# Causal attention on one core: row maxima from q_hi and k_hi alone, in pairs of 64-row matmuls, and turned by transfers

## The chip, the cores and the metric

One core of a Trainium2 chip runs the whole kernel. The metric is the time of one execution on the device in microseconds (us), the median of three runs. The engines: TensorE (PE; PEld is its loading of weights), VectorE (DVE), ScalarE (ACT), GpSimd (POOL), and the Sync engine (SP), which here only issues transfers. Each has its own instruction stream, and they wait for each other on semaphores.

## The reference

A small language tower for token ids of shape (2, 2048): a token mixer of four layers, then attention, then a routed feed-forward layer. The change concerns the attention alone, 16 heads of 64 over 2048 positions and two sequences:

```python
latent_kv = x @ w_kv_down                  # (2, 2048, 256) @ (256, 128)
kv = latent_kv @ w_kv_up
k, v = (kv[..., :HD], kv[..., HD:])        # HD = 16 heads * 64
q = (x @ w_q).reshape(Bx, Tx, N_HEAD, HEAD_SIZE)
att = jnp.einsum('bqhd,bkhd->bhqk', q, k) * scale
att = jnp.where(causal, att, -jnp.inf)
att = jax.nn.softmax(att, axis=-1)
y = jnp.einsum('bhqk,bkhd->bqhd', att, v)
```

Everything is float32.

## The kernel before, in words

`build_attention` works on 32 **jobs**, one for each head of each sequence. T = 2048 positions are four blocks of QB = 512 queries and sixteen chunks of P = 128 keys. A job has NS = 40 **steps** (`STEPS`), one for each pair of a query block and a key chunk on or below the diagonal. All five engines run the same loop: `run` calls `job` once as a prologue, then four jobs a round (`HEADS_PER_ROUND`) in a loop of 7 rounds, then the last four. The order on each engine is the order in which `job` writes its steps; `weave` lays out beside the steps what prepares the next job.

Precision: a float32 number x is held as x_hi (rounded to the type that TensorE takes in one pass, `F32R`) and x_lo = x - x_hi. A score k.q is k_hi.q_hi + k_hi.q_lo + k_lo.q_hi. The head's 64 numbers fill half of the array's 128 rows, so two of these products go in one matmul (line 1339): `k_hh` holds k_hi in both halves of the partitions, `q_hl` q_hi in one half and q_lo in the other. The third product (line 1340) is `k_lo` against `q_hm`: in one half k_lo against q_hi; in the other half both are zero but for one row (`row`), in which `k_lo` holds ones and `q_hm` minus the maximum of each query. So the scores come out of TensorE with the maximum taken off, and ScalarE takes the exponential straight from PSUM (lines 1234, 1238).

In step s TensorE issues the scores of step s + 4 (`LAG`), then what `weave` lists, then the three value matmuls of step s (1351, 1352, 1354: v_lo.e_hi, v_hi.e_hi, v_hi.e_lo). ScalarE makes e and, in 16 of the 40 steps, e_hi; GpSimd makes e_hi in the other 24 (1145), after masking the diagonal block (1141), and e_lo in 16 (1128); VectorE makes e_lo in 24 (1319).

What prepares the next job, and what the change touches:

- **split** (one for each of 4 blocks of 512 columns, in steps 0 to 8): ScalarE rounds q into `q_hl` (1219) and k into both halves of `k_hh` (1220, 1221); VectorE writes q_lo (1282) and k_lo (1285, event `los`); GpSimd copies q_hi from `q_hl` to `q_hm` (1158, event `q_hi2`), after its roundings and splittings of that step.
- **max**: 40 `UNITS` (i, u), spread over the steps, about one in each. TensorE multiplies `q_hl` of 128 queries with up to 512 keys of `k_hh` (1412) into one of three PSUM banks `ps_max` (`MAX_RING`); VectorE takes the maximum of each query (1304, or 1300 with the causal mask) into `part_max`. Twenty-eight units have 512 columns, four each 384, 256 and 128. Ahead of the first unit of a block TensorE waits for `los` and `k_dup`; ahead of each unit for the bank's last read.
- **max_end** (after the last unit of each block): VectorE joins the parts to `minus_max` (1312).
- **turn** (two or more steps later): four matmuls of 128 columns with an identity (1423) turn `minus_max` from one number a partition to a row in the bank `ps_m`, which the projections of q, k and v use too; ScalarE copies the row into `q_hm` (1225).
- Sync stores each output block and its row of sums (1077, 1078) when ScalarE has copied them from PSUM, and loads the weights of the next pair of heads.

Of the kernel before, what the change touches and what calls it, by code (L numbers as in the profile page):

```python
# [852 lines left out]
def build_attention(nc, d, x_t, c_t, o_t, sums):  # L853
# [43 lines left out]
    with ExitStack() as ctx:  # L897
# [30 lines left out]
        minus_max = sb("at_minus_max", [P, NQT, VW], F32R)  # L928
        ident_f = sb("at_ident_f", [P, P])
        ident_r = sb("at_ident_r", [P, P], F32R)  # L930
# [23 lines left out]
        turned = steps("at_turned", NQB)  # L954
        turned_drained = steps("at_turned_drained", NQB)
# [3 lines left out]
        q_hi2 = steps("at_q_hi2", NQB)  # L959
# [50 lines left out]
        def weave(hh, rnd, runs, more):  # L1010

            at = {s: [] for s in range(NS)}
            if not more:
                return at
            if hh % 2 == 1:
                for n in range(NP):  # L1020
                    at[n + n // 2].append(("proj", n, n // 2 + n % 2 * NQB))
            first, after = 3 if hh % 2 == 1 else 1, NP + NP // 2
            for c in range(NQB):
                at[first - 1 + (3 if hh % 2 == 1 else 2) * c].append(("split", c, c))
            if projects_values(hh, rnd, runs):
                for c in range(NQB):
                    at[after + 1 + 2 * c].append(("v", c, c))
                    at[after + 2 + 2 * c].append(("v_split", c, c))

            last = NS - 2  # L1030
            for n, (i, u) in enumerate(UNITS):
                s = max(first + n * (last - first) // NU, first + 3 * (i // KPQ))
                at[s].append(("max", n, (i, u)))
                if i % KPQ == KPQ - 1 and u == i // KPQ:
                    at[s].append(("max_end", u, u))
                    at[max(s + 2, after + 2 * NQB + 1 + u)].append(("turn", u, u))
            return at
# [24 lines left out]
        def _(sp):  # L1062
# [8 lines left out]
            def store(g, hh, rnd):  # L1071
                b, h = hh // 2, hh % 2
                for qb in range(NQB):
                    cols = slice(b * T + qb * QB, b * T + (qb + 1) * QB)
                    i = qb % O_RING
                    sp.wait_ge(o_copied.sem, o_copied.done(g, qb + 1))
                    sp.dma_start(o_t[bass.ds(rnd * P + h * HD, HD), cols], o_sb[i][0:HD, :]).then_inc(o_stored[i], 16)
                    sp.dma_start(sums[bass.ds(rnd * 2 + h, 1), cols], o_sb[i][HD:HD + 1, :]).then_inc(o_stored[i], 16)

            for i in range(O_RING):  # L1080
                sp.sem_inc(o_stored[i], STORES)
            load_qk(0)
            load_v(0)
            with nc.Fori(0, PAIRS - 1, engines=(sp.engine,), hint_back_edge=True) as rnd:
                for hh in range(HEADS_PER_ROUND):

                    if hh == 1:
                        sp.wait_ge(v_full.sem, v_full.done(rnd * B + 1))
                        load_v(rnd + 1)
                    if hh == 2:  # L1090
                        sp.wait_ge(proj_full.sem, proj_full.done(rnd * B + 1))
                        load_qk(rnd + 1)
                    store(rnd * HEADS_PER_ROUND + hh, hh, rnd)
            for hh in range(HEADS_PER_ROUND):
                store((PAIRS - 1) * HEADS_PER_ROUND + hh, hh, PAIRS - 1)
# [4 lines left out]
        def _(pool):  # L1100
            start(pool, [q_hi2, e_masked, e_rounded_pool, e_split_pool, v_rounded])
            pool.memset(ident_f[:], 0.0).then_inc(zeroed, 1)
            pool.memset(mask_qk[:], 0.0).then_inc(zeroed, 1)
            pool.memset(zeros[:], 0.0).then_inc(zeroed, 1)
            pool.wait_ge(zeroed, 3)
            pool.affine_select(out=ident_f[:], in_=ident_f[:], compare_op=ALU.not_equal, fill=1.0, base=0,
                               pattern=[[-1, P]], channel_multiplier=1).then_inc(masks_set, 1)

# [4 lines left out]
            def job(g, hh, rnd, more, runs):  # L1113
# [3 lines left out]
                hi = slice(h * HD, h * HD + HD)  # L1117
                todo = weave(hh, rnd, runs, more)
                for s in range(NS):
# [27 lines left out]
                    for what, n, c in todo[s]:  # L1147
                        if what == "split":
# [11 lines left out]
                            pool.wait_ge(q_hi2.sem, q_hi2.done(g + 1, c + 1))  # L1160
# [12 lines left out]
        def _(act):  # L1173
            start(act, [proj_drained, v_drained, turned_drained, q_hi, k_hi, k_dup, e_ready, e_rounded_act, o_copied])
            act.wait_ge(masks_set, 3)
            act.wait_ge(zeroed, 3)
            act.activation(ident_r[:], ident_f[:], ACT.Copy).then_inc(constants, 1)
            for i in range(NQB):
                act.activation(minus_max[:, i * KPQ:(i + 1) * KPQ, :],
                               zeros[:, 0:KPQ * VW].rearrange("p (a b) -> p a b", a=KPQ),  # L1180
                               ACT.Copy).then_inc(constants, 1)
# [6 lines left out]
            def job(g, hh, rnd, more, runs):  # L1188
# [5 lines left out]
                row = (1 - hn) * HD  # L1194
# [55 lines left out]
        def _(dve):  # L1250
            start(dve, [los, max_read, max_step, e_split_dve, v_split])

            dve.wait_ge(zeroed, 3)
            dve.wait_ge(masks_set, 3)
            for h in range(2):
                other = slice((1 - h) * HD, (1 - h) * HD + HD)
                for c in range(NQB):
                    cs = slice(c * QB, (c + 1) * QB)
                    dve.tensor_copy(q_hm[h][other, cs], zeros[other, :]).then_inc(halves_zero, 1)
                    dve.tensor_copy(k_lo[h][other, cs], zeros[other, :]).then_inc(halves_zero, 1)  # L1260
            dve.wait_ge(halves_zero, 4 * NQB)
# [7 lines left out]
            def job(g, hh, rnd, more, runs):  # L1269
# [6 lines left out]
                for s in range(NS):  # L1276
                    for what, n, c in todo[s]:
# [28 lines left out]
                        elif what == "max_end":  # L1306
# [4 lines left out]
                            dve.wait_ge(turned.sem, turned.done(g, c + 1))  # L1311
                            dve.tensor_reduce(minus_max[:, ts, (1 - hn) * HD], part_max[:, ts, :], AX.X, ALU.max,
# [13 lines left out]
        def _(pe):  # L1326
            start(pe, [proj_full, v_full, turned, max_full, s_full, pv_done])
            def scores(g, s, h):
# [28 lines left out]
            def job(g, hh, rnd, more, runs):  # L1357
# [8 lines left out]
                for s in range(NS):  # L1366
# [3 lines left out]
                    for what, n, c in todo[s]:  # L1370
                        if what == "proj":
                            at = bn * T + (c % NQB) * QB
                            if n == 0:

                                pe.wait_ge(turned_drained.sem, turned_drained.done(g))
                                pe.wait_ge(w_qk_in, weights_in(rnd, hh, 32))
# [9 lines left out]
                        elif what == "v":  # L1386
                            at = bv * T + c * QB

                            if c == 0:
                                pe.wait_ge(w_v_in, weights_in(rnd, hh, 16))  # L1390
                                pe.wait_ge(turned_drained.sem, turned_drained.done(g))
# [6 lines left out]
                        elif what == "max":  # L1398
                            i, u = c
                            if n == 0 and not runs:  # L1400
                                pe.wait_ge(masks_set, 3)
                                pe.wait_ge(constants, 1 + NQB + 2 * B)
                                pe.wait_ge(halves_zero, 4 * NQB)
                                pe.wait_ge(rows_one, 2 * NQB)
                            if u == 0 and i % KPQ == 0:

                                pe.wait_ge(los.sem, los.done(g + 1, 2 * (i // KPQ + 1)))
                                pe.wait_ge(k_dup.sem, k_dup.done(g + 1, i // KPQ + 1))

                            pe.wait_ge(max_read.sem, max_read.done(g + 1, n + 1 - MAX_RING))  # L1410
                            w = min((i + 1) * P - u * QB, QB)
                            pe.matmul(ps_max[n % MAX_RING][:, 0:w], q_hl[hn][:, i * P:(i + 1) * P],  # L1412
                                      k_hh[hn][:, u * QB:u * QB + w], start=True, stop=True).then_inc(max_full.sem, 1)
                        elif what == "turn":

                            if c == 0:
                                pe.wait_ge(proj_drained.sem, proj_drained.done(j))
                                if projects_values(hh, rnd, runs):
                                    pe.wait_ge(v_drained.sem, v_drained.done(jv))
                            pe.wait_ge(turned_drained.sem, turned_drained.done(g + 1, c))  # L1420
                            pe.wait_ge(max_step.sem, max_step.done(g + 1, c + 1))
# [868 lines left out]
def build(nc, d, out):  # L2290
# [6 lines left out]
    o_t = nc.dram_tensor("attention_t", [HEADS_HD, TOKENS], F32, kind="Internal").ap()  # L2297
    x_rows = nc.dram_tensor("x_rows", [TOKENS, D + E], F32, kind="Internal").ap()
    mixer_semaphores = []
    build_token_mixer(nc, d, h_mixed, mixer_semaphores)  # L2300
    with ExitStack() as ctx:
# [3 lines left out]
        build_attention(nc, d, x_t, c_t, o_t, sums)  # L2305
# [81 lines left out]
```

## Time and profile before

| | us |
|---|---|
| median of 3 runs | 3459.49 (3457.32 to 3460.97) |
| the profiled execution | 3457.91 |
| its span, first to last instruction | 3456.2 |

| engine | busy, us | share of the span |
|---|---|---|
| TensorE, matmuls | 3061.2 | 89% |
| TensorE, weight loads | 2208.1 | 64% |
| VectorE | 2573.6 | 74% |
| GpSimd | 2125.5 | 61% |
| ScalarE | 1991.1 | 58% |

The page divides the span in 40 slices; attention fills those from about 950 to 2980 us, in which TensorE's digit is 9 (90% or more) throughout. Matmuls are pipelined: a row gives a matmul's start and modelled duration, and the next one starts before that duration is over. What a matmul costs in a stream is therefore read as the distance between starts. The chain that ended last is followed back only into the last stage, so it tells nothing of attention; there the stretches, waits and the timeline are read.

### The profile page before, as it was taken

The page shows a single profiled execution, that of the slowest core. Times are in us where ns is not written, and L with a number is a line of the kernel's source. Part 1 is how long each engine was busy: PE and PEld are TensorE (multiplying, and loading weights), DVE is VectorE, ACT ScalarE, POOL GpSimd, SP SyncE. Part 2 cuts the span into 40 slices and gives each one's busy share as a digit, 9 for nine tenths or more (in the row PEclk, how much of TensorE's full clock was granted, in tenths as well). Part 3 has the DMA queues.
Part 4 walks back from the last instruction along what each step waited for, and adds up shares of the span by engine and source line. Part 5 has one row for each costly group of instructions (what it writes and reads, how often), then busy time and mean ns, then how long its engine had stood idle before and what let it go on. Part 6 is the DMA issues. An engine that isn't in the chain of part 4 may idle for free. (4 is left out here: it accounts for less than half of the span.)

```text
span 3456.2 us, 58570 instructions
## 1 busy us (share of the span) xinstructions
PE 3061.2 (89%) x14262; PEld 2208.1 (64%) x14262; DVE 2573.6 (74%) x4834; ACT 1991.1 (58%) x3783; POOL 2125.5 (61%) x2649
## 2 busy tenths in 40 slices
PE   6999999998689999999999999999999999688297
PEld 4676777776356666666666666666666666466186
DVE  5888888887587787777777778778777777465654
ACT  4555555555356666667667666666666766300164
POOL 3565667565347777776777777777777777500154
PEclk9999999999889999999999999999999999899599
DMA  4000100000200000000000000000000000342244
GB/s 135 7 13 1 31 1 25 1 1 13 66 4 11 12 11 14 9 10 13 9 12 13 9 12 11 9 12 13 9 11 11 11 9 10 105 140 105 60 120 92
DMA packets 70833, 100.28 MB, mean 29 GB/s; under 512 B 16224, under 2 KB 48224, under 8 KB 70240
## 3 DMA queue, kind: packets, MB, share of 16 engines
q1 hardware_dynamic: 52320, 74.24, 7.2%
q0 software_dynamic: 7680, 12.72, 1.9%
q10 hardware_dynamic: 10496, 9.51, 0.8%
q8 instruction: 128, 2.10, 0.3%
q14 instruction: 209, 1.71, 0.2%
HBM read 62.50 MB, written 33.95 MB: 28 GB/s over the span
## 5 line engine op out<-in xcount | busy, mean ns | idle before, releaser
L1234 ACT ACTIVATE at_e<-at_ps_s 128x512 f32<-128x512 f32 (+3 forms) x1280 | 672.0, 530 | 409.2 <-PE at_ps_s L1340 387.5
L1128 POOL TENSOR_TENSOR at_e_lo<-at_e,at_e_hi 128x512 fp32r<-128x512 f32 x512 | 690.9, 1356 | 257.0 <-ACT at_e_hi L1238 204.1
L1304 DVE TENSOR_REDUCE at_part_max<-at_ps_max 128x1 f32<-128x512 f32 x768 | 520.0, 685 | 142.3 <-PE at_ps_max L1412 136.8
L1412 PE MATMUL at_ps_max<-at_k_hh,at_q_hl 128*128 128x512 f32 (+3 forms) x1280 | 502.6, 409 | 69.8 <-DVE at_k_lo L1285 38.3
L1319 DVE TENSOR_TENSOR at_e_lo<-at_e,at_e_hi 128x512 fp32r<-128x512 f32 (+3 forms) x768 | 511.5, 667 | 70.8 <-POOL at_e_hi L1145 67.4
L1145 POOL TENSOR_SCALAR at_e_hi<-at_e 128x512 fp32r<-128x512 f32 (+3 forms) x768 | 474.5, 618 | 145.3 <-POOL at_e L1141 97.3
L1339 PE MATMUL at_ps_s<-at_q_hl,at_k_hh 128*128 128x512 f32 (+3 forms) x1280 | 478.8, 374 | 41.3 <-ACT at_e_hi L1238 21.6
L1351 PE MATMUL at_ps_o<-at_e_hi,at_v_lo 128*66 128x512 f32 (+3 forms) x1280 | 473.5, 370 | 0.5 <-POOL at_e_hi L1145 0.5
L1354 PE MATMUL at_ps_o<-at_e_lo,at_v_hi 128*66 128x512 f32 (+3 forms) x1280 | 464.1, 363 | 9.9 <-DVE at_e_lo L1319 8.7
L1340 PE MATMUL at_ps_s<-at_q_hm,at_k_lo 128*128 128x512 f32 (+3 forms) x1280 | 469.5, 367 | 0.0
L1352 PE MATMUL at_ps_o<-at_e_hi,at_v_hi 128*66 128x512 f32 (+3 forms) x1280 | 461.4, 360 | 0.0
L470 DVE SCALAR_TENSOR_TENSOR tm_u<-tm_xin,tm_conv_w,tm_u 128x512 f32<-128x512 f32 x384 | 392.9, 1043 | 58.0 <-ACT tm_xin L350 48.9
L1412 PEld LDWEIGHTS at_ps_max<-at_k_hh,at_q_hl 128*128 128x128 f32 x1280 | 241.7, 191 | 172.5 <-issue 78.8
L1339 PEld LDWEIGHTS at_ps_s<-at_q_hl,at_k_hh 128*128 128x128 f32 x1280 | 242.7, 190 | 153.7 <-ACT at_e_hi L1238 35.0
L1300 DVE CUSTOM_DVE_ANT_0 at_ps_max<-at_ps_max,at_mask_qk 128x128 f32<-128x128 f32 (+3 forms) x512 | 252.9, 494 | 100.2 <-PE at_ps_max L1412 92.5
L1238 ACT ACTIVATE at_e_hi<-at_ps_s 128x512 fp32r<-128x512 f32 x512 | 303.7, 593 | 0.0
L1340 PEld LDWEIGHTS at_ps_s<-at_q_hm,at_k_lo 128*128 128x128 f32 x1280 | 242.8, 190 | 37.8
L324 POOL TENSOR_TENSOR tm_u<-tm_u,tm_gate 128x512 f32<-128x512 f32 x128 | 174.0, 1392 | 125.4 <-DVE tm_u L536 125.4
L1354 PEld LDWEIGHTS at_ps_o<-at_e_lo,at_v_hi 128*66 128x66 f32 x1280 | 175.7, 137 | 108.4 <-DVE at_e_lo L1319 19.6
L1141 POOL TENSOR_SCALAR_AFFINE_SELECT at_e<-at_e 128x128 f32<-128x128 f32 x512 | 184.5, 360 | 95.7 <-ACT at_e L1234 48.8
L1352 PEld LDWEIGHTS at_ps_o<-at_e_hi,at_v_hi 128*66 128x66 f32 x1280 | 175.7, 137 | 92.7 <-issue 9.3
L653 PE MATMUL tm_ring_d<-tm_w_out,tm_u 128*128 128x256 f32 x1024 | 227.2, 379 | 1.6 <-POOL tm_u L324 1.5
(248 smaller groups left out, 5918.9 us busy)
## 6 DMA issues: line engine op xcount, KB each, us to landing
attention_t<-at_o_sb SPq DMA_DIRECT2D x128, 128.0 KB
ro_o_slab<-attention_t SPq DMA_DIRECT2D x8, 2048.0 KB, 11.1
ex_w_up<-in_w_up SPq DMA_DIRECT2D x8, 768.0 KB, 4.2
ex_w_dn<-in_w_dn SPq DMA_DIRECT2D x8, 768.0 KB, 5.8
tm_done<-in_w_in SPq DMA_DIRECT2D x8, 512.0 KB, 4.8
h_mixed<-tm_done SPq DMA_DIRECT2D x8, 512.0 KB, 2.8
la_rows<-h_mixed SPq DMA_DIRECT2D x8, 512.0 KB, 4.6
ro_rows<-h_mixed SPq DMA_DIRECT2D x8, 512.0 KB, 5.2
```

Of the source, the lines that this page charges most:

```text
L470: dve.scalar_tensor_tensor(out=acc, in0=xin[:, c, j:j + BLK], scalar=conv_w[:, l, c, j:j + 1], in1=acc, op0=ALU.mult, op1=ALU.add).then_in ...
L1128: pool.tensor_tensor(e_lo[sn % E_RING][:, off:], e[sn % E_RING][:, off:], e_hi[sn % E_RING][:, off:].bitcast(F32), ALU.subtract).then_inc( ...
L1145: pool.tensor_scalar(e_hi[sn % E_RING][:, off:], e[sn % E_RING][:, off:], 1.0, 1.0, ALU.mult, ALU.mult).then_inc(e_rounded_pool.sem, 1)
L1234: act.activation(e[sn % E_RING][:, off:], ps_s[sn % S_RING][:, off:], ACT.Exp, scale=SCALE).then_inc(e_ready.sem, 1)
L1304: dve.tensor_reduce(part_max[:, i, u:u + 1], ps_max[n % MAX_RING][:, 0:w], AX.X, ALU.max).then_inc(max_read.sem, 1)
L1319: dve.tensor_tensor(e_lo[sn % E_RING][:, off:], e[sn % E_RING][:, off:], e_hi[sn % E_RING][:, off:].bitcast(F32), ALU.subtract).then_inc(e ...
L1339: pe.matmul(out[:, off:], k_hh[h][:, keys], q_hl[h][:, queries], start=True, stop=False)
L1340: pe.matmul(out[:, off:], k_lo[h][:, keys], q_hm[h][:, queries], start=False, stop=True).then_inc(s_full.sem, 1)
L1351: pe.matmul(out[:, off:], v_lo[b][:, kc, h, :], e_hi[i][:, off:], start=(kc == 0), stop=False)
L1352: pe.matmul(out[:, off:], v_hi[b][:, kc, h, :], e_hi[i][:, off:], start=False, stop=False)
L1354: pe.matmul(out[:, off:], v_hi[b][:, kc, h, :], e_lo[i][:, off:], start=False, stop=(s in ENDS)).then_inc(pv_done.sem, 1)
L1412: pe.matmul(ps_max[n % MAX_RING][:, 0:w], q_hl[hn][:, i * P:(i + 1) * P], k_hh[hn][:, u * QB:u * QB + w], start=True, stop=True).then_inc( ...
```

## The change

1. **One set of maxima for a product less.** The maximum matmuls take `q_hm` instead of `q_hl`, with 64 rows: q_hi.k_hi alone. GpSimd now copies q_hi into both halves of `q_hm`, so both halves of the array can do it: unit n uses the lower 64 rows if n is even, the upper if odd. Both units of a pair are issued at the place of the odd one, one behind the other, into different banks. TensorE waits ahead of a block's first unit for GpSimd's two copies instead of VectorE's `los`; `los` is now waited for ahead of the scores. In the scores the other half of `q_hm` meets the zeros of `k_lo`, so the product is the same.
2. **The turn is by transfers.** TensorE's four matmuls, ScalarE's copy and their events go, with the identity. `minus_max` shrinks to one column for each tile. Sync, at the place of max_end, waits for VectorE's maxima of the block and for the last value matmul of the job before, sends the block's 512 numbers to a row in DRAM (`max_row`), waits for that, and fetches the row into `q_hm`. Sync's program now goes through the steps as the others do, with turns and stores in their order.
3. Semaphores, constants and the zeroing of `q_hm` follow.

The diff, cut to that:

```diff
         def _(sp):
+            def turn(g, hh, c):
+                hn, cs = (hh + 1) % 2, slice(c * QB, (c + 1) * QB)
+                row = (1 - hn) * HD
+                sp.wait_ge(max_step.sem, max_step.done(g + 1, c + 1))
+                sp.wait_ge(pv_done.sem, pv_done.done(g - 1))
+                sp.dma_start(max_row[0, cs].rearrange("(t p) -> p t", p=P),
+                             minus_max[:, c * KPQ:(c + 1) * KPQ].bitcast(F32),
+                             allow_slow_non_contiguous=True).then_inc(max_out[c].sem, 16)
+                sp.wait_ge(max_out[c].sem, max_out[c].done(g + 1))
+                sp.dma_start(q_hm[hn][row:row + 1, cs].bitcast(F32), max_row[:, cs]).then_inc(turned[c].sem, 16)
+            def job(g, hh, rnd, more, runs):
...
+                todo = weave(hh, rnd, runs, more)
+                for s in range(NS):
+                    for what, n, c in todo[s]:
+                        if what == "max_end":
+                            turn(g, hh, c)
+                    if runs and s in ENDS:
+                        store(g, hh, rnd, ENDS.index(s))
...
         def _(pool):
                             pool.tensor_scalar(q_hm[h][hi, cs], q_hl[h][hi, cs].bitcast(F32), 1.0, 1.0, ALU.mult,
                                                ALU.mult).then_inc(q_hi2.sem, 1)
-                            pool.wait_ge(q_hi2.sem, q_hi2.done(g + 1, c + 1))
+                            pool.tensor_scalar(q_hm[h][other, cs], q_hl[h][hi, cs].bitcast(F32), 1.0, 1.0, ALU.mult,
+                                               ALU.mult).then_inc(q_hi2.sem, 1)
+                            pool.wait_ge(q_hi2.sem, q_hi2.done(g + 1, 2 * (c + 1)))
...
         def _(act):
-                        elif what == "turn":
-                            cs = slice(c * QB, (c + 1) * QB)
-                            act.wait_ge(turned.sem, turned.done(g + 1, c + 1))
-                            act.activation(q_hm[hn][row:row + 1, cs], ps_m[row:row + 1, :],
-                                           ACT.Copy).then_inc(turned_drained.sem, 1)
...
         def _(pe):
                 if kc == 0:
-                    pe.wait_ge(turned_drained.sem, turned_drained.done(g, qb + 1))
-                    pe.wait_ge(q_hi2.sem, q_hi2.done(g, qb + 1))
+                    pe.wait_ge(turned[qb].sem, turned[qb].done(g))
+                    pe.wait_ge(los.sem, los.done(g, 2 * (qb + 1)))
+                    pe.wait_ge(q_hi2.sem, q_hi2.done(g, 2 * (qb + 1)))
...
                             if u == 0 and i % KPQ == 0:
-                                pe.wait_ge(los.sem, los.done(g + 1, 2 * (i // KPQ + 1)))
+                                pe.wait_ge(q_hi2.sem, q_hi2.done(g + 1, 2 * (i // KPQ + 1)))
                                 pe.wait_ge(k_dup.sem, k_dup.done(g + 1, i // KPQ + 1))
-                            pe.wait_ge(max_read.sem, max_read.done(g + 1, n + 1 - MAX_RING))
-                            w = min((i + 1) * P - u * QB, QB)
-                            pe.matmul(ps_max[n % MAX_RING][:, 0:w], q_hl[hn][:, i * P:(i + 1) * P],
-                                      k_hh[hn][:, u * QB:u * QB + w], start=True, stop=True).then_inc(max_full.sem, 1)
-                        elif what == "turn":
...
-                            for t in range(KPQ):
-                                mm = pe.matmul(ps_m[0:VW, t * P:(t + 1) * P], minus_max[:, c * KPQ + t, :],
-                                               ident_r[:], start=True, stop=True)
-                            mm.then_inc(turned.sem, 1)
+                            if n % 2 == 1:
+                                pe.wait_ge(max_read.sem, max_read.done(g + 1, n + 1 - MAX_RING))
+                                for m in (n - 1, n):
+                                    i, u = UNITS[m]
+                                    half = slice(m % 2 * HD, m % 2 * HD + HD)
+                                    w = min((i + 1) * P - u * QB, QB)
+                                    pe.matmul(ps_max[m % MAX_RING][:, 0:w], q_hm[hn][half, i * P:(i + 1) * P],
+                                              k_hh[hn][half, u * QB:u * QB + w], start=True,
+                                              stop=True).then_inc(max_full.sem, 1)
```

## Rows read from the trace of the kernel before

**Rows 1.** The page's part 1: busy time and share of the span by engine.
```profile
PE 3061.2 (89%) x14262; PEld 2208.1 (64%) x14262; DVE 2573.6 (74%) x4834; ACT 1991.1 (58%) x3783; POOL 2125.5 (61%) x2649
```

**Rows 2.** Stretches: us, busy us by engine, TensorE's clock, DMA share.
```profile
1485.00:1980.00 495.00, 461.62 (x2244) 324.53 (x2243) 379.39 (x745) 334.49 (x647) 360.63 (x491) 0.99 0.05 11
```

**Rows 3.** By tile at_ps_s: ns min/median/max, first and last start in us.
```profile
L1339 PE MATMUL at_ps_s<-at_q_hl,at_k_hh x1280: 220/393/713, 990.9 to 2973.2; 128*128 128x512 f32 x128, 128*128 128x384 f32 x19, 128*128 128x128 f32 x19, 128*128 128x256 f32 x17
```

**Rows 4.** Timeline, TensorE from 1531 us: start, us, operation, weights' rows*columns.
```profile
1531.63 0.39 PE L1412 MATMUL at_ps_max<-at_k_hh,at_q_hl 128*128 128x512 f32 x1
1531.87 0.39 PE L1351 MATMUL at_ps_o<-at_e_hi,at_v_lo 128*66 128x512 f32 x1
1532.10 0.39 PE L1352 MATMUL at_ps_o<-at_e_hi,at_v_hi 128*66 128x512 f32 x1
```

**Rows 5.** Waits of TensorE's matmuls, 990 to 2975 us: total, times, longest.
```profile
PE at_ps_max L1412 <- DVE at_k_lo L1285: 37.8, 41, 2.2
...
PE at_ps_max L1412 <- DVE at_part_max L1304: 21.2, 37, 1.5
...
PE at_ps_m L1423 <- DVE at_minus_max L1312: 13.4, 17, 1.1
...
PE at_ps_s L1339 <- ACT at_q_hm L1225: 3.6, 6, 0.7
```

**Rows 6.** Timeline, all engines from 1500 us: a load, short matmuls, a start.
```profile
1502.48 0.19 PEld L1412 LDWEIGHTS at_ps_max<-at_k_hh,at_q_hl 128*128 128x128 f32 x1
...
1503.00 0.22 PE L1352 MATMUL at_ps_o<-at_e_hi,at_v_hi 128*66 128x128 f32 x1
...
1503.06 0.22 PE L1354 MATMUL at_ps_o<-at_e_lo,at_v_hi 128*66 128x128 f32 x1
...
1503.59 0.50 PE L1339 MATMUL at_ps_s<-at_q_hl,at_k_hh 128*128 128x512 f32 x1 [0.30 <-ACT at_e L1234]
...
1503.92 0.40 PE L1340 MATMUL at_ps_s<-at_q_hm,at_k_lo 128*128 128x512 f32 x1
```

**Rows 7.** Timeline, TensorE from 1532.5 us: four turn matmuls, the next.
```profile
1533.02 0.41 PE L1423 MATMUL at_ps_m<-at_ident_r,at_minus_max 128*66 128x128 f32 x4
1533.27 0.44 PE L1412 MATMUL at_ps_max<-at_k_hh,at_q_hl 128*128 128x512 f32 x1
```

**Rows 8.** DMA: a queue's packets and share; an issue's KB, us to landing.
```profile
q1 hardware_dynamic: 52320, 74.24, 7.2%
...
ro_o_slab<-attention_t SPq DMA_DIRECT2D x8, 2048.0 KB, 11.1
```

**Rows 9.** Timeline, GpSimd's copies of q_hi, two jobs, blocks 0 and 1.
```profile
1443.01 0.61 POOL L1158 TENSOR_SCALAR at_q_hm<-at_q_hl 64x512 fp32r<-64x512 f32 x1 [0.29 <-POOL at_e_hi L1145]
...
1449.21 0.74 POOL L1158 TENSOR_SCALAR at_q_hm<-at_q_hl 64x512 fp32r<-64x512 f32 x1 [0.27 <-POOL at_e_hi L1145]
...
1499.00 0.62 POOL L1158 TENSOR_SCALAR at_q_hm<-at_q_hl 64x512 fp32r<-64x512 f32 x1 [0.85 <-POOL at_e_hi L1145]
...
1505.00 0.62 POOL L1158 TENSOR_SCALAR at_q_hm<-at_q_hl 64x512 fp32r<-64x512 f32 x1 [0.27 <-POOL at_e_hi L1145]
```

**Rows 10.** Timeline, TensorE's first maxima of the same blocks.
```profile
1442.32 0.50 PE L1412 MATMUL at_ps_max<-at_k_hh,at_q_hl 128*128 128x128 f32 x2 [0.44 <-DVE at_k_lo L1285]
...
1447.97 0.73 PE L1412 MATMUL at_ps_max<-at_k_hh,at_q_hl 128*128 128x512 f32 x1
...
1500.38 0.49 PE L1412 MATMUL at_ps_max<-at_k_hh,at_q_hl 128*128 128x128 f32 x2 [1.70 <-DVE at_k_lo L1285]
...
1504.48 0.50 PE L1412 MATMUL at_ps_max<-at_k_hh,at_q_hl 128*128 128x512 f32 x1 [0.16 <-DVE at_k_lo L1285]
```

**Rows 11.** Groups of instructions: VectorE's reads: count, busy us, mean ns.
```profile
L1304 DVE TENSOR_REDUCE at_part_max<-at_ps_max 128x1 f32<-128x512 f32 x768 | 520.0, 685 | 142.3 <-PE at_ps_max L1412 136.8
```

More of the change, by code:

```diff
@@ L952, in build_attention @@
         v_split = steps("at_v_split", NQB)
-        turned = steps("at_turned", NQB)
-        turned_drained = steps("at_turned_drained", NQB)
+        max_out = [steps(f"at_max_out{c}", 16) for c in range(NQB)]
+        turned = [steps(f"at_turned{c}", 16) for c in range(NQB)]
         k_dup = steps("at_k_dup", NQB)
@@ L958, in build_attention @@
         q_hi = steps("at_q_hi", NQB)
-        q_hi2 = steps("at_q_hi2", NQB)
+        q_hi2 = steps("at_q_hi2", 2 * NQB)
         los = steps("at_los", 2 * NQB)
@@ L1035, in weave @@
                     at[s].append(("max_end", u, u))
-                    at[max(s + 2, after + 2 * NQB + 1 + u)].append(("turn", u, u))
             return at
@@ L1069, in load_v, with store @@
                 sp.dma_start(w_v[:], d["w_v"][bass.ds(pair, 1)].rearrange("a p n -> (a p) n")).then_inc(w_v_in, 16)
-            def store(g, hh, rnd):
+            def store(g, hh, rnd, qb):
                 b, h = hh // 2, hh % 2
[L1073 to L1078, printed above, removed]
+                cols = slice(b * T + qb * QB, b * T + (qb + 1) * QB)
+                i = qb % O_RING
+                sp.wait_ge(o_copied.sem, o_copied.done(g, qb + 1))
+                sp.dma_start(o_t[bass.ds(rnd * P + h * HD, HD), cols], o_sb[i][0:HD, :]).then_inc(o_stored[i], 16)
+                sp.dma_start(sums[bass.ds(rnd * 2 + h, 1), cols], o_sb[i][HD:HD + 1, :]).then_inc(o_stored[i], 16)
@@ new lines, in job @@
+            def job(g, hh, rnd, more, runs):
+                if runs and hh == 1 and more and not isinstance(rnd, int):
+                    sp.wait_ge(v_full.sem, v_full.done(rnd * B + 1))
+                    load_v(rnd + 1)
+                if runs and hh == 2 and more and not isinstance(rnd, int):
+                    sp.wait_ge(proj_full.sem, proj_full.done(rnd * B + 1))
+                    load_qk(rnd + 1)
+                todo = weave(hh, rnd, runs, more)
[5 more added lines that the diff above has]
+                        store(g, hh, rnd, ENDS.index(s))
@@ L1080, in _ @@
             for i in range(O_RING):
                 sp.sem_inc(o_stored[i], STORES)
+            for ev in max_out + turned:
+                sp.sem_inc(ev.sem, ev.start)
             load_qk(0)
             load_v(0)
[L1084 to L1093, printed above, removed]
@@ L1094, in _ @@
-            for hh in range(HEADS_PER_ROUND):
-                store((PAIRS - 1) * HEADS_PER_ROUND + hh, hh, PAIRS - 1)
+            run(sp, job)
             for i in range(O_RING):
@@ L1101, in _ @@
             start(pool, [q_hi2, e_masked, e_rounded_pool, e_split_pool, v_rounded])
-            pool.memset(ident_f[:], 0.0).then_inc(zeroed, 1)
             pool.memset(mask_qk[:], 0.0).then_inc(zeroed, 1)
             pool.memset(zeros[:], 0.0).then_inc(zeroed, 1)
-            pool.wait_ge(zeroed, 3)
-            pool.affine_select(out=ident_f[:], in_=ident_f[:], compare_op=ALU.not_equal, fill=1.0, base=0,
-                               pattern=[[-1, P]], channel_multiplier=1).then_inc(masks_set, 1)
+            pool.wait_ge(zeroed, 2)
             pool.affine_select(out=mask_qk[:, QB - P:], in_=mask_qk[:, QB - P:], compare_op=ALU.is_ge, fill=MASKED,
@@ L1117, in job @@
                 hi = slice(h * HD, h * HD + HD)
+                other = slice((1 - h) * HD, (1 - h) * HD + HD)
                 todo = weave(hh, rnd, runs, more)
@@ L1173, in _ @@
         def _(act):
[L1174 to L1181, printed above, removed]
+            start(act, [proj_drained, v_drained, q_hi, k_hi, k_dup, e_ready, e_rounded_act, o_copied])
+            act.wait_ge(masks_set, 2)
+            act.wait_ge(zeroed, 2)
             for b in range(B):
@@ L1251, in _ @@
             start(dve, [los, max_read, max_step, e_split_dve, v_split])
-            dve.wait_ge(zeroed, 3)
-            dve.wait_ge(masks_set, 3)
+            dve.wait_ge(zeroed, 2)
+            dve.wait_ge(masks_set, 2)
             for h in range(2):
@@ L1258, in _ @@
                     cs = slice(c * QB, (c + 1) * QB)
-                    dve.tensor_copy(q_hm[h][other, cs], zeros[other, :]).then_inc(halves_zero, 1)
                     dve.tensor_copy(k_lo[h][other, cs], zeros[other, :]).then_inc(halves_zero, 1)
-            dve.wait_ge(halves_zero, 4 * NQB)
+            dve.wait_ge(halves_zero, 2 * NQB)
             for h in range(2):
@@ L1326, in _ @@
         def _(pe):
-            start(pe, [proj_full, v_full, turned, max_full, s_full, pv_done])
+            start(pe, [proj_full, v_full, max_full, s_full, pv_done])
             def scores(g, s, h):
@@ L1373, in job @@
                             if n == 0:
-                                pe.wait_ge(turned_drained.sem, turned_drained.done(g))
+                                if runs:
+                                    pe.wait_ge(v_drained.sem, v_drained.done(rnd * B + (hh - 1) // 2 + 1))
                                 pe.wait_ge(w_qk_in, weights_in(rnd, hh, 32))
@@ L2297, in build @@
     o_t = nc.dram_tensor("attention_t", [HEADS_HD, TOKENS], F32, kind="Internal").ap()
+    max_row = nc.dram_tensor("attention_max_row", [1, TOKENS // d["x"].shape[1]], F32, kind="Internal").ap()
     x_rows = nc.dram_tensor("x_rows", [TOKENS, D + E], F32, kind="Internal").ap()
```

26 lines of the change are left out of this document (8 added, 18 removed).

## The prediction, made before the changed kernel ran

> **What bounds the kernel now.** I first read the page's shares: TensorE 89% of the span, VectorE 74%, GpSimd 61%, ScalarE 58% [rows 1]. The change touches only attention, so the next view is the table of stretches of that stage: TensorE is busy 461.62 of 495 us (93%), VectorE 379, GpSimd 361, ScalarE 334, and the granted clock is at its upper level (0.99, that is 2.4 GHz) [rows 2]. The stage runs 32 jobs of 40 steps; its first score matmul starts at 990.9 us and its last at 2973.2 [rows 3], so a job takes 1982/32 = 61.9 us and a step 1.55 us. Busy per job: TensorE 57.7 us, VectorE 47.3, GpSimd 45, ScalarE 42 (the stretches' figures over eight jobs). TensorE binds, with others close behind. The timeline of a quiet stretch shows how: 512-column matmuls begin every 0.23 us without a gap [rows 4], each with its weights loaded under the one before, as the load at 1502.48 under the matmul of that time [rows 6]. TensorE's list of waits has eight lines of over 3 us, from 37.8 to 3.6, that add up to only 128 us in the stage; the largest are 37.8 for the low half of k ahead of a block's first maximum and 21.2 for a bank of the maxima, and 13.4 are for the reduced maxima [rows 5]. So what TensorE is spared or given counts nearly in full, and the next engine is some 10 us a job away.
>
> **Part 1, fewer columns.** The 40 maximum matmuls of a job are 28 of 512 columns and 4 each of 384, 256 and 128. A 512-column one begins 0.23 us before the next matmul [rows 4], a 128-column one 0.06 [rows 6], and so by columns 0.17 and 0.12 for the two between: 28 x 0.23 + 4 x 0.35 = 7.8 us a job. The change pairs neighbours; if both of a pair stream together, it costs the wider: 19 x 0.23 + 0.12 = 4.5 us. That would spare 3.3 us a job, **-107 us** in all. If they don't stream together, it spares nothing.
>
> **Part 2, the turn leaves TensorE and ScalarE.** Sixteen matmuls a job go. The four of a block take 0.25 us from their start to the next matmul [rows 7], 1 us a job, 32 us; the wait for the reduced maxima, 13.4 us, goes from TensorE with them [rows 5]. **-45 us**, of which I count 40, as what was late there is partly late a moment later. ScalarE is spared the 128 writes of one row each; it isn't the bound, I count nothing. In their place the Sync queue waits for the maxima (and for the previous job's last value matmul, long past by then), sends 512 numbers of 4 bytes to DRAM, waits, and fetches a 2 KB row. Behind these waits stand only the output stores and the two weight loads. Price: the trace has no transfer in 4-byte pieces. The queue that carries most has 52320 packets in 7.2% of 16 engines' span [rows 8], 76 ns each, so 512 pieces are 2.4 us on 16 engines. The slowest kind of whole transfer near attention, 2 MB, lands in 11.1 us [rows 8]. So a turn of two transfers is 5 us, if each takes its packets' time, to 22 us. Blocks of maxima end in steps 3 to 5, 11 to 12, 22 to 23 and 37, and the scores that need them are issued in steps 36, 40, 48 and 60: the shortest lead is 23 steps, 35 us. The stores wait up to a turn longer, and a store's buffer is wanted again 12 steps (18 us) or more later. Cover holds, **0 us**; without it each late turn would cost TensorE its excess over 35 us.
>
> **Part 3, another engine opens the maxima.** Before, a block's first maximum waited for VectorE's low half of k. Now it waits for GpSimd to have written q_hi twice, behind GpSimd's own rounding and splitting of the exponentials. One copy is 0.61 to 0.74 us, and in one job GpSimd ends its one copy of block 0 at 1443.62 and of block 1 at 1449.95; TensorE's maxima began at 1442.32 and 1447.97 [rows 9, 10]. With 0.7 us for the second copy that is 2.0 and 2.7 us of new waiting. In the next job: 1499.62 against 1500.38 (nothing) and 1505.62 against 1504.48 (1.8 us) [rows 9, 10]. Blocks 2 and 3 are written 5 steps or more before use (steps 3 to 8 against 11 to 24), and cost nothing. So 6.5 us in two jobs, 104 us over 32, at most; since the other engines catch up meanwhile and TensorE's later waits on them shrink, I take two thirds, **+70 us**, bounds +30 and +104. GpSimd's busy time goes from 45 to 48 us a job, still under TensorE's.
>
> **Part 4, maxima in twos.** VectorE meets the even maximum at its old place but gets it a step later, and behind it on VectorE stands the split of an exponential three steps ahead of its use. From one pair to the next VectorE has about two reads of 0.685 us [rows 11] and one or two splits; its busy share of 77% [rows 2] makes 2.4 us in two steps of 3.1. It keeps up with about a step of slack: 0 to +30 us, I take **+10**. The wait for the banks asks only for the read of the previous pair's first.
>
> **Part 5, changing between 128-row and 64-row matmuls.** This is 2 changes a pair, 640 pairs, 1280 changes, and the trace has no row of one: each matmul of the stage is shown with 128 rows (the 128 ahead of the star) [rows 4, 6]. The lower bound is nothing: 128-column and 66-column weights alternate at the usual 0.23 us [rows 4]. The upper bound is an array that has to run empty and start again. A 512-column matmul is shown 0.40 us long [rows 6] at a pitch of 0.23 [rows 4], so running empty is 0.17 us. A matmul that starts after a wait, its weights not loaded ahead, is 0.33 us ahead of the next instead of 0.23 [rows 6], so starting costs 0.10. That is 0.27 a change; in the pair the second half may further start 0.10 late, as its weights come second. So 0 to 0.64 us a pair, 0 to +410 us. Emptying alone is 0.34 a pair, +218. I take 0.48, halfway between emptying alone and the full price, **+307 us**. My reason to stand on this side: all overlap in [rows 4] is between matmuls and loads of one shape of rows, and each pair is wedged between full matmuls, so no run of equal shape ever gets longer than two.
>
> The page "TensorEngine Tiling (Array Packing)" of the Trainium skill says under Key Properties that changing the tiling mode, unlike changing the tile, drains the TensorE. No run here shows it yet. [...]
>
> **The sum**, against the profiled execution's 3457.9 us (its span 3456.2; the median of the runs is 3459.5): -107 - 40 + 70 + 10 + 307 = +240. Where TensorE gets slower, its waits on others shrink: of the 128 us of [rows 5] 37.8 and 13.4 are already counted, of the 77 left I take off 70. **+170 us: 3628 us.** With emptying alone it is 240 - 89 - 70, 3539 us; with the full 0.64 a pair 240 + 103 - 70, 3731.
>
> **The rivals.**
> Rival 1, changes of shape are free (or nearly). Part 5 falls away and TensorE's 107 us are real. Then -107 - 40 + 70 + 10 = -67, and as TensorE has 5 us a job less to do, GpSimd (48) and VectorE (47) stand in its way more: some 30 us of new waits. About 3420 us, 3350 to 3460 by the bounds. For it: [rows 4] shows no cost at changes of the columns. It is the one clear way to a faster kernel.
> The page "TensorE: Matmul & The Clock Gate" of the skill (Part 3, packing small matmuls) says that matmuls in different row groups run at the same time, starting some 4 ns apart. That bears on Part 1 and is of this rival's side; no row here shows two matmuls at once.
> Rival 2, changes are free but the two don't run together: the packing doesn't do what it says. -40 + 70 + 10 = +40, about 3500 us.
> Rival 3, changes are free and the pairs do overlap, but GpSimd's two copies are paid in full and push its splits late, so that GpSimd sets the pace from the start of each job: +104 for Part 3, +30 for Part 4 and 50 us of new waits against -147: +37, 3495 us. It decides from about 4.5 us of new waiting a job.
> Rival 4, a turn takes over 35 us. Each would then hold the scores: 5 us over, in 32 jobs, is +160 on rival 1's time. Against it: [rows 8].
>
> **Chances.** Changes cost as forecast (0.34 to 0.64 a pair): 0.50. Something between, up to 0.3 a pair: 0.10, 3430 to 3540. Rival 1: 0.27. Rival 2: 0.05. Rival 3: 0.06. Rival 4: 0.02. The range, 3390 to 3700, leaves out the best of rival 1 and the dearest changes. Faster by over 0.2% (7 us, about what a measurement can tell): 0.28, nearly all of it rival 1. Within 0.2%: 0.05. Slower: 0.67.
>
> **What would show it.** Part 5: in the timeline the first 64-row matmul begins over 0.3 us after the last score matmul instead of 0.23, and the value matmul behind the pair likewise; a pair from that score matmul to the value matmul takes 0.8 to 1.1 us; by rival 1 it takes 0.46. Part 1: the two starts of a pair are closer than 0.1 us (rival 2: 0.23). Part 2: no line for the turn on TensorE and ScalarE, the Sync queue's waits still end early, no wait of the scores on a transfer. Part 3: waits of the maxima on GpSimd's q_hm of 1 to 3.3 us a job in place of the 37.8 us on k's low half. Part 4: VectorE's wait for TensorE's maxima grows, TensorE's for VectorE's splits stays under 30 us. I am wrong if the clock falls in the stage, if changes are free, or if TensorE's waits on GpSimd exceed 104 us.

## The result, and the profile after

The changed kernel takes 3669.3 us (median of 4, 3667.1 to 3672.5) against 3458.6 before: ratio 1.060, 95% interval 1.059 to 1.062. The forecast was 3628 us in a range of 3390 to 3700. The profiled execution, 3667.1 us, is read here. The page's head and its part 1, busy time by engine, of the changed kernel; they answer to [rows 1]:

```profile
span 3665.1 us, 57305 instructions
...
PE 3186.9 (87%) x13750; PEld 2089.1 (57%) x13750; DVE 2635.7 (72%) x4826; ACT 1930.8 (53%) x3650; POOL 2258.9 (62%) x2775
```

TensorE has 512 matmuls fewer and is busy 126 us longer. The next two views of the changed kernel run from its first score matmul to its last. The stretch (length, busy us by engine in the order of the page, TensorE's clock, DMA share, as in [rows 2]):

```profile
997.30:3178.90 2181.60, 1971.22 (x8469) 1180.71 (x8467) 1573.17 (x2938) 1285.01 (x2470) 1584.23 (x2094) 0.95 0.06 10
```

The first three lines of TensorE's waits (us in total, times, longest, as in [rows 5]):

```profile
PE at_ps_max L1419 <- POOL at_q_hm L1171: 81.3, 31, 2.9
PE at_ps_o L1353 <- POOL at_q_hm L1171: 50.4, 25, 2.5
PE at_ps_o L1356 <- DVE at_e_lo L1320: 34.8, 28, 2.2
```

The stage went from 1982 us [rows 3] to 2182. The 37.8 us of waits for k's low half have become 131.7 us for GpSimd's copies (the second line is the wait of block 1: TensorE waits at the place of the even unit, the pair goes out a step later at the odd one, and between them stand value matmuls that don't need the copies), and the mean granted clock fell from 0.99 to 0.95. The timeline of TensorE around a pair, as in [rows 4] (x2 is the pair, in one line):

```profile
1609.28 0.39 PE L1341 MATMUL at_ps_s<-at_q_hl,at_k_hh 128*128 128x512 f32 x1
1609.51 0.39 PE L1342 MATMUL at_ps_s<-at_q_hm,at_k_lo 128*128 128x512 f32 x1
1609.83 0.50 PE L1419 MATMUL at_ps_max<-at_k_hh,at_q_hm 64*128 64x512 f32 x2
1610.26 0.44 PE L1353 MATMUL at_ps_o<-at_e_hi,at_v_lo 128*66 128x512 f32 x1
1610.54 0.40 PE L1354 MATMUL at_ps_o<-at_e_hi,at_v_hi 128*66 128x512 f32 x1
1610.77 0.40 PE L1356 MATMUL at_ps_o<-at_e_lo,at_v_hi 128*66 128x512 f32 x1
```

The two of a pair start 3 ns apart in the trace and stream together. But the pair starts 0.32 us after the last score matmul instead of 0.23 [rows 4], the value matmul 0.43 after the pair, and the one behind it 0.28: 0.09 + 0.20 + 0.05 = 0.34 us for the two changes of shape. Over all pairs between a score and a value matmul at the 2.4 GHz level the median is the same, 0.34.

The timeline of the changed kernel from 1497 us, TensorE's matmuls and one weight load (PEld): a stall, in the brackets of the first line, and what follows it:

```profile
1497.04 0.39 PE L1419 MATMUL at_ps_max<-at_k_hh,at_q_hm 64*128 64x128 f32 x2 [2.65 <-POOL at_q_hm L1171]
...
1497.61 0.74 PE L1341 MATMUL at_ps_s<-at_q_hl,at_k_hh 128*128 128x512 f32 x1
...
1498.14 0.63 PE L1342 MATMUL at_ps_s<-at_q_hm,at_k_lo 128*128 128x512 f32 x1
1498.15 0.76 PEld L1387 LDWEIGHTS at_ps_m<-c_t,at_w_k 128*128 128x128 f32 x2
1498.57 1.91 PE L1387 MATMUL at_ps_m<-c_t,at_w_k 128*128 128x512 f32 x2
```

TensorE stood still for 2.65 us, and then 512 columns take 0.43 us (1498.14 to 1498.57): the 1.2 GHz level. The clock's records in the trace hold 52 such falls in the stage, 227 us at that level, against 6 and 23 us before. All 52 come just after TensorE stood still: 49 after one wait of 1.5 to 2.9 us, 3 after two or three that make 1.6 to 2.6. The reverse doesn't hold: of 66 waits of 1.5 us and more in this stage 17 have no fall right behind them, nine of these 2.4 to 2.8 us long.

**The account used below.** From the starts of TensorE's matmuls in this stage I add up, for each kernel: the usual distances to the next matmul (columns at 2.4 GHz + 18 ns; for projections, turns and changes of shape the lower quartile of the same two neighbours), what the 1.2 GHz level adds, and the rest, which is waiting.

| kernel | stage | usual distances | waiting | low clock | falls |
|---|---|---|---|---|---|
| before | 1982 | 1705 | 267 | 10 | 6 |
| changed | 2182 | 1810 | 277 | 94 | 52 |
| turn by transfer alone | 1967 | 1675 | 265 | 27 | 18 |
| full rows in pairs | 2097 | 1675 | 360 | 62 | 43 |
| copies on ScalarE | 2061 | 1777 | 245 | 39 | 22 |
| both of these | 1996 | 1675 | 273 | 48 | 28 |
| 64 rows one by one | 2318 | 2066 | 179 | 73 | 27 |
| filler matmuls | 2150 | 1884 | 234 | 31 | 18 |
| transfers, earlier maxima | 1954 | 1675 | 262 | 18 | 10 |
| earlier maxima alone | 1972 | 1705 | 264 | 3 | 1 |

The quartiles are rough to some 30 us between kernels with different neighbours; the stage and the low clock are not. One such error is known: a wait that recurs at one place counts as a usual distance. The changed kernel and the one with copies on ScalarE have the same matmuls, but their usual distances differ by 33 us. That is one place, between a projection of q and a job's first pair, 15 times 3.24 us in the changed kernel and 1.09 in the other. So some 32 of the changed kernel's 1810 us are waiting for GpSimd: 1778 and 309 are nearer. The rows of the two other kernels that have both 64-row matmuls and GpSimd's copies hold the like.

### The profile page after: what moved, and what is told of

Read it like the earlier page. It is cut to its first block and busy times, and to the rows that moved or that the text cites. A ratio compares the mean times of both kernels' runs of the same rounds, so it can differ in the third digit from the quotient of the medians.

```text
span 3665.1 us, 57305 instructions
## 1 busy us (share of the span) xinstructions
PE 3186.9 (87%) x13750; PEld 2089.1 (57%) x13750; DVE 2635.7 (72%) x4826; ACT 1930.8 (53%) x3650; POOL 2258.9 (62%) x2775
## 5 line engine op out<-in xcount | busy, mean ns | idle before, releaser
L1139 POOL TENSOR_TENSOR at_e_lo<-at_e,at_e_hi 128x512 fp32r<-128x512 f32 x512 | 721.8, 1420 | 220.5 <-ACT at_e_hi L1240 166.6
L1320 DVE TENSOR_TENSOR at_e_lo<-at_e,at_e_hi 128x512 fp32r<-128x512 f32 (+3 forms) x768 | 568.8, 746 | 62.1 <-POOL at_e_hi L1156 59.4
L1353 PE MATMUL at_ps_o<-at_e_hi,at_v_lo 128*66 128x512 f32 (+3 forms) x1280 | 536.1, 419 | 63.5 <-POOL at_q_hm L1171 50.4
L1156 POOL TENSOR_SCALAR at_e_hi<-at_e 128x512 fp32r<-128x512 f32 (+3 forms) x768 | 451.7, 588 | 145.4 <-POOL at_e L1152 96.0
L1356 PE MATMUL at_ps_o<-at_e_lo,at_v_hi 128*66 128x512 f32 (+3 forms) x1280 | 479.5, 375 | 35.3 <-DVE at_e_lo L1320 34.8
L1354 PE MATMUL at_ps_o<-at_e_hi,at_v_hi 128*66 128x512 f32 (+3 forms) x1280 | 475.2, 371 | 0.0
L1419 PE MATMUL at_ps_max<-at_k_hh,at_q_hm 64*128 64x512 f32 (+3 forms) x1280 | 332.2, 484 | 101.0 <-POOL at_q_hm L1171 81.3
L1353 PEld LDWEIGHTS at_ps_o<-at_e_hi,at_v_lo 128*66 128x66 f32 x1280 | 178.6, 140 | 271.7 <-issue 206.2
L1152 POOL TENSOR_SCALAR_AFFINE_SELECT at_e<-at_e 128x128 f32<-128x128 f32 x512 | 210.3, 411 | 198.3 <-ACT at_e L1236 146.7
L1419 PEld LDWEIGHTS at_ps_max<-at_k_hh,at_q_hm 64*128 64x128 f32 x1280 | 125.6, 193 | 341.1 <-issue 235.7
```

The lines of the kernel that those rows point to most:

```text
L1139: pool.tensor_tensor(e_lo[sn % E_RING][:, off:], e[sn % E_RING][:, off:], e_hi[sn % E_RING][:, off:].bitcast(F32), ALU.subtract).then_inc( ...
L1156: pool.tensor_scalar(e_hi[sn % E_RING][:, off:], e[sn % E_RING][:, off:], 1.0, 1.0, ALU.mult, ALU.mult).then_inc(e_rounded_pool.sem, 1)
L1320: dve.tensor_tensor(e_lo[sn % E_RING][:, off:], e[sn % E_RING][:, off:], e_hi[sn % E_RING][:, off:].bitcast(F32), ALU.subtract).then_inc(e ...
L1353: pe.matmul(out[:, off:], v_lo[b][:, kc, h, :], e_hi[i][:, off:], start=(kc == 0), stop=False)
L1354: pe.matmul(out[:, off:], v_hi[b][:, kc, h, :], e_hi[i][:, off:], start=False, stop=False)
L1356: pe.matmul(out[:, off:], v_hi[b][:, kc, h, :], e_lo[i][:, off:], start=False, stop=(s in ENDS)).then_inc(pv_done.sem, 1)
```

## The experiments

**Turn by transfer alone.** The kernel before with the Sync queue's turn; maxima as they were.

```diff
-  if n % 2 == 1: for m in (n - 1, n): matmul(..., q_hm[hn][half, ...], k_hh[hn][half, ...])
+  matmul(ps_max[n % MAX_RING][:, 0:w], q_hl[hn][:, ...], k_hh[hn][:, ...])   # waits for los
```

> The kernel before with only the turn changed: the maxima are turned by the two transfers; the maximum matmuls stay 128 rows of q_hl, one by one, behind VectorE's los. My theory: the turn is hidden on the Sync queue and TensorE is spared 32 us of matmuls and 13 us of waiting, so 3458 - 40 = 3418 us (3405 to 3435). Rival 1, what TensorE is spared returns as waits on ScalarE and VectorE: 3450 to 3460. Rival 2, the transfers are late for the scores: over 3470, with waits of the scores on a transfer.

Measured 3444.5 us, ratio 0.996 (0.994 to 0.997): a gain, 15 us where I gave 40. The usual distances fell by 30 us, as the 32 of the removed matmuls. The 13 us of waiting came back elsewhere, and the clock took 17, in 12 more falls. The first two lines of TensorE's waits in this kernel's stage:

```profile
PE at_ps_max L1412 <- DVE at_part_max L1304: 46.1, 35, 2.9
PE at_ps_max L1412 <- DVE at_k_lo L1285: 44.2, 34, 2.7
```

They were 21.2 and 37.8 [rows 5]. So this is between my figure and rival 1. TensorE has no wait on a transfer in this stage. How long the first one of a turn takes, the one in 4-byte pieces, is in the changed kernel's DMA issues (times issued, KB each, median us from issue to landing):

```profile
attention_max_row<-at_minus_max SPq DMA_DIRECT2D x128, 2.0 KB, 8.2
```

It landed after 8.2 us, well under the lead of 35. The trace has no landing of the second one; that it is in time is read from TensorE, which never waits for it.

**Copies on ScalarE.**

```diff
-  pool.tensor_scalar(q_hm[h][hi, cs], ...); pool.tensor_scalar(q_hm[h][other, cs], ...)
+  act.activation(q_hm[hn][hi, cs], q_raw[hi, cs], ACT.Copy); act.activation(q_hm[hn][other, cs], q_raw[hi, cs], ACT.Copy)
```

> The changed kernel, but ScalarE writes both halves of q_hm straight from q_raw, and GpSimd has no copy left. My theory: TensorE's 132 us of waits on GpSimd's copies and most of the 227 us at the 1.2 GHz level behind them go, some 95 us each in time: 3470 to 3530 us, with fewer than 15 falls of the clock in the stage (52 in the changed kernel). Rival, the clock falls because 64-row matmuls do less, whatever the waits: the falls stay near 50 and the time is 3560 to 3600. Rival, the waits only move to ScalarE's copies: 3640 or more.

3549.9 us (one execution), 119 less, 20 us over the slow end of my range. The falls went from 52 to 22, more than the 15 I gave, but with the same 64-row matmuls, which speaks against the rival that these cause them. Part of the waiting moved to ScalarE, which now makes 8 more copies a job. The first three lines of TensorE's waits:

```profile
PE at_ps_s L1335 <- ACT at_e L1230: 57.6, 48, 1.9
PE at_ps_s L1335 <- ACT at_e_hi L1234: 32.1, 30, 1.8
PE at_ps_max L1413 <- ACT at_k_hh L1222: 27.9, 27, 1.8
```

**Full rows in pairs.**

```diff
-  half = slice(m % 2 * HD, m % 2 * HD + HD); matmul(..., q_hm[hn][half, ...], k_hh[hn][half, ...])
+  matmul(..., q_hm[hn][:, ...], k_hh[hn][:, ...])        # k_lo's row: 0.5 instead of 1.0
```

> The changed kernel with the same waits, pairs and places, but each maximum matmul takes all 128 rows: both halves hold q_hi and k_hi, so it gives twice the product, and the row of ones in k_lo holds 0.5 instead, so the scores come out the same. No change of shape is left (0 for 1280), and the two of a pair can't stream together. My theory, as read in the changed kernel's timeline: a pair loses 0.34 us of changes and gains 0.17 to 0.23 of streaming, so 3669 - 218 + 107 = 3560 us (3530 to 3590), the waits on GpSimd staying at 110 to 150 us. Rival, the changes of shape cost nothing and the whole loss is GpSimd's: the time rises by the streaming, to 3720 to 3780.

3580.6 us (one execution), 89 less, in the range; the rival's sign is wrong. The 89 are no clean price of the pairs: by the table (with 1778 for 1810) the usual distances fell by 103 us and the low clock by 32, and 51 came back as waiting. Streaming each maximum alone, at twice the columns, is cheaper than changing the array's shape to stream two together. And the clock still fell 43 times, with no 64-row matmul in the kernel, because the waits on GpSimd stayed, as the first two lines of TensorE's list of them show:

```profile
PE at_ps_max L1418 <- POOL at_q_hm L1171: 83.9, 31, 3.3
PE at_ps_o L1353 <- POOL at_q_hm L1171: 56.1, 31, 2.7
```

**64 rows one by one.**

```diff
-  if n % 2 == 1: wait; for m in (n - 1, n): matmul(... half of m ...)
+  wait; matmul(ps_max[n % MAX_RING][:, 0:w], q_hm[hn][half, ...], k_hh[hn][half, ...])   # half of n
```

> The changed kernel, but each 64-row maximum matmul is issued alone at its own step, halves in turn: twice the changes of shape (2560 for 1280) and no two together. My theory, 0.17 us a change: + 218 for the changes + 107 for the streams, 3990 us, from 3900 if part of it is hidden behind other waits. Rival, it is the pair that costs, two matmuls into two banks at once, and a lone 64-row matmul costs as one of 128 rows: 3670 to 3780.

3808.9 us (one execution), 140 more, not 320; it is past the rival's range too. A lone 64-row matmul costs the same two changes as a pair, as TensorE's timeline in this kernel shows:

```profile
1702.90 0.40 PE L1342 MATMUL at_ps_s<-at_q_hm,at_k_lo 128*128 128x512 f32 x1
1703.23 0.33 PE L1415 MATMUL at_ps_max<-at_k_hh,at_q_hm 64*128 64x128 f32 x1
1703.49 0.45 PE L1353 MATMUL at_ps_o<-at_e_hi,at_v_lo 128*66 128x512 f32 x1
1703.77 0.39 PE L1354 MATMUL at_ps_o<-at_e_hi,at_v_hi 128*66 128x512 f32 x1
```

That is 0.33 in, 0.26 behind 128 columns (0.06 without a change, [rows 6]), and 0.28 behind the first value matmul: again 0.10, 0.20 and 0.05, so the price doesn't depend on the columns. The usual distances rose by 256 us, less than 325, as some steps hold two maxima, which still go together. The rest of the miss is waiting (277 to 179) and clock (94 to 73): a slower TensorE waits less. That absorption I had in the prediction and left out here.

**Filler matmuls.**

```diff
+  if runs and i // KPQ < 2:
+      wait_ge(max_read, ...)
+      for f in range(6): matmul(ps_max[n % MAX_RING][:], k_hh[h][:, 0:P], q_hl[h][:, 0:QB])
   wait_ge(q_hi2, ...)
```

> The changed kernel, with six more 512-column matmuls (of the job's own finished q and k, 128 rows, into the bank that the next maxima overwrite) ahead of TensorE's wait for GpSimd's copies, at blocks 0 and 1 of each job: 1.4 us of work, done inside waits that were 1.3 to 2.9 us long. Nothing else is changed, and no result is used. My theory, the clock falls because TensorE stands still there: the falls go from 52 to under 25, the 94 us that the 1.2 GHz level costs become 30 to 50, and the kernel with more work is faster than the changed one, 3600 to 3640 us. Rival, the clock falls for other reasons (64-row matmuls): the falls stay, and the time is 3669 to 3700.

3638.5 us, ratio to before 1.052 (1.050 to 1.054), 31 us less than the changed kernel with more work done, as forecast. The usual distances rose by 74 us, waiting fell by 43, and the clock gave back 63: 18 falls for 52. The place of the stall at 1497 us, in TensorE's timeline of this kernel, behind the six fillers:

```profile
1495.00 1.95 PE L1412 MATMUL at_ps_max<-at_q_hl,at_k_hh 128*128 128x512 f32 x6
1498.01 0.44 PE L1353 MATMUL at_ps_o<-at_e_hi,at_v_lo 128*66 128x512 f32 x1 [1.06 <-POOL at_q_hm L1171]
1498.29 0.39 PE L1354 MATMUL at_ps_o<-at_e_hi,at_v_hi 128*66 128x512 f32 x1
1498.52 0.40 PE L1356 MATMUL at_ps_o<-at_e_lo,at_v_hi 128*66 128x512 f32 x1
```

The wait is 1.06 us long, and behind it 512 columns take 0.23 (1498.29 to 1498.52): the 2.4 GHz level. The 64-row matmuls are the same here, so it is TensorE's standing still that makes most of the falls.

**Full rows, copies on ScalarE.** Both edits.

> Both edits at once: the changed kernel with both q_hm copies on ScalarE and with maxima of all 128 rows in pairs (0.5 in k_lo's row of ones). What is left of the change is the turn by transfers, the pairs' places and q_hi alone. My theory, the losses add: full rows gained 89 us beside GpSimd's waits and the copies on ScalarE 119, so 3669 - 89 - 119 = 3461 us (3435 to 3475), as the kernel before. Rival, the changes of shape only cost where TensorE also waits: 3520 to 3550, no better than with the copies on ScalarE alone.

3484.5 us, ratio 1.007 (1.005 to 1.009), 185 of the 211 us undone; the sum was to be 208, and the time is 9 us over my range. Beside the copies on ScalarE, full rows are worth 65 us, not 89: nearly additive. What is left in the stage is, by the table, the clock: 48 us for 10 before, in 28 falls for 6. Waiting is 273 for 267 in all; its largest line is now ScalarE's e, 59.9 us.

**Transfers and earlier maxima; earlier maxima alone.** The maxima of a block read q_lo, not k_lo, so they can wait for the first half of `los`.

```diff
-  pe.wait_ge(los.sem, los.done(g + 1, 2 * (i // KPQ + 1)))
+  pe.wait_ge(los.sem, los.done(g + 1, 2 * (i // KPQ) + 1))      # the scores wait for the rest
```

> The kernel before with the turn by transfers, and a block's first maximum waits for the low half of q alone, which it reads, not for that of k, which only the scores read (they wait for it now). VectorE's q_lo ends 0.7 to 1.6 us ahead of its k_lo. My theory: of the 44 us that TensorE waits for k_lo with transfers alone most go, and with them most falls of the clock (18, at 1.5 us each): 3444 - 25 - 15 = 3405 us (3390 to 3425). Rival, VectorE is the same time late for the reads of the maxima behind k_lo, and TensorE waits there: 3435 to 3450.

> The kernel before with that earlier wait alone, the turn still on TensorE and ScalarE. My theory: the 37.8 us of waits for k_lo shrink by half or more: 3459 - 25 = 3434 us (3420 to 3445). Rival, as above: within 7 us of 3459.

3433.2 us (ratio 0.993, 0.991 to 0.995) and 3446.5 (0.997, 0.995 to 0.998). Each gains 11 to 12 us over the same kernel with the later wait, where I gave 40 and 25. Both miss their range on the slow side and are faster than their rival's. The falls shrink from 18 to 10 and from 6 to 1. In the first of the two the 44.2 us for k_lo have become 20.8 for q_lo, and waits for e grew from 8.1 to 18.0:

```profile
PE at_ps_max L1413 <- DVE at_part_max L1304: 49.9, 45, 2.9
...
PE at_ps_max L1413 <- DVE at_q_hl L1282: 20.8, 15, 1.7
```

The version with both is faster than the kernel before and the changed one.

## Why the prediction came out as it did

The sign, the cause I put first and the range held; 3669 is 41 us over the forecast. Two large terms were off, in opposite directions, and nearly cancelled: the changes of shape were 89 us too dear, and the slower clock, 84 us, was not in the sum. That the total came so near is in part luck.

- **Part 1** (-107): the mechanism is right. The pair streams as one, 3 ns apart. The Trainium skill, "TensorE: Matmul & The Clock Gate" (Part 3, packing small matmuls), has matmuls in different row groups start some 4 ns apart; the trace's 3 ns agree.
- **Part 5** (+307) was too large. A pair's changes are 0.34 us, 218 in all, not 0.48. By the Trainium skill, "TensorEngine Tiling (Array Packing)" (Key Properties), a change of the tiling mode drains TensorE; the trace agrees in that each pair pays 0.34 us. The sum is what I had priced as emptying twice, 0.17 each, but it falls as 0.09 on the way in and 0.25 on the way out, so that it is emptying and nothing else is not shown. Parts 1 and 5 together are +111 by this price; the table's 103 us between the changed kernel and full rows agree. Rivals 1 and 2 fall.
- **Part 3** (+70, at most +104): the waits on GpSimd are 131.7 us, 94 over those for k_lo, inside the bounds but 24 over what I took. By my own signs they miss: 131.7 us are 4.1 us a job, where I gave 1 to 3.3, and over the 104 that I named as a sign of being wrong. Two things lie behind their length. Block 1's wait, 50.4 us, stands a step ahead of the pair that needs it; no run moved it to the odd unit. And the second copy isn't a repeat of the first. By tile at_q_hm in the changed kernel (ns min/median/max, first and last start in us):

```profile
L1169 POOL TENSOR_SCALAR at_q_hm<-at_q_hl x128: 610/617/993, 953.6 to 3099.6; 64x512 fp32r<-64x512 f32 x128
...
L1171 POOL TENSOR_SCALAR at_q_hm<-at_q_hl x128: 612/936/941, 954.6 to 3100.4; 64x512 fp32r<-64x512 f32 x128
```

  Median 617 ns, then 936, where I took 0.7. Of the second copies 78 took some 936 ns and 50 some 613; the slow ones ran beside VectorE's subtractions (lines 1283, 1286, 1320) for 734 ns of their length on average, the fast ones for 74.
- **The clock** (+84, 10 to 94) is the step that failed: the sum had no term for it. A long wait of TensorE is mostly paid twice, in its length and at 1.2 GHz behind it. I had the fall of the clock only among the signs of being wrong, and it came; the filler matmuls show the cause.
- **Part 2** (-40): the transfers are hidden, as said, TensorE lost 30 us of work, and the 13.4 us of waiting went from that line. Alone it brought 15, as the waiting came back elsewhere and the clock fell more often.
- **Part 4** (+10): VectorE's splits are waited for 34.8 us, over the 30 I gave; they were 8.7 before, so the term is +26. No run separates it from the rest.
- **The absorption** (-70) came. The terms as measured, -107 - 43 + 94 + 26 + 218 + 84, are +272, and the stage got 199 longer: as what is left, 73 us were absorbed. By name TensorE's waits for e, for ScalarE's e_hi and for VectorE's reads of the maxima fell together from 64 to 33 us.

By the table (with 1778 and 309): usual distances +73 (changes and streams +103, the turn -30), clock +84, waiting +42, together +199 us in the stage. The stage's first score starts 6 us later, and the rest of the 210 is in the stages behind it. Rival 3 had the right mechanism for Part 3, GpSimd's copies at the start of a job, but as its price only waits.

## What to carry to other kernels

Packing two half-height matmuls has to pay for the way in and out: going to 64 rows and back costs 0.34 us here and a shared 512-column stream gives back 0.23, so a lone pair between full matmuls loses. By these figures, as an estimate, two such pairs in a row would win; no run tried that. When an operation moves to another engine, look at what that engine has queued ahead of it and at who stands still meanwhile; on TensorE count the slower clock behind a long wait as well. A wait placed on an event that covers more than what is read costs time: here 11 to 12 us, a third to a quarter of the waits that named it. So does, perhaps, one placed a step ahead of what it guards, as the changed kernel's for block 1; that is not tested.

## What the runs showed of the hardware

- Two 64-row matmuls in the two halves of the array start 3 ns apart; a change from 128 rows to 64 adds 0.09 us, the one back 0.20 and 0.05 behind it; behind 128 columns it is the same 0.20.
- Six matmuls of no use ahead of a wait made the kernel 31 us faster, by keeping TensorE's clock up: 18 falls for 52.
- GpSimd's 64x512 copies took from 610 to 993 ns in the changed kernel, the second ones mostly some 613 or some 936. It isn't the way from one half of the partitions to the other that costs: 50 of 128 such copies took 613, and in 64 rows one by one 25 of 128 within a half took over 900. The slow second copies are those beside VectorE's subtractions; that this is the cause was not tried.
- 512 numbers of 4 bytes from 128 partitions to DRAM land 8.2 us after their issue (median of 128).
